# Eight-core recommendation tower: the first dense product computed with the gathered rows stationary, started on half rows

## What was changed

n1 is computed as the other stages are: X stationary, weights moving, one accumulator for each of the two fields. Its result is copied out by ScalarE, turned by a "hidden" fill (four transposes for each field and half, sixteen in all), and ScalarE applies the bias (a value per partition after the transposes) and the rectifier to the turned blocks, then copies the high part; VectorE writes the low part. The two first rows are gathered as four half rows, first halves first. The first product starts on two blocks of field 0's first half; units 0 and 1 are walked field by field. Three units are loaded ahead of the gathers rather than two, the rest follow the first half row; the pair gathers wait for the split of unit 7 rather than unit 2. Three more warm-up matmuls follow the first transposes.

```diff
-L_NOT, L_PAIR, L_REST, L_FROM = 0, NOTS, SLOTS, SLOTS + F
+L_NOT, L_PAIR, L_REST, L_FROM = 0, 2 * NOTS, NOTS + SLOTS, NOTS + SLOTS + F
-EARLY = {(0, 3): 2, (1, 1): 3}
+EARLY = {(0, 0): 2, (0, 1): 3}
-TURNED = ("n1",)
-BIAS_AT = 1
+BIAS_AT = 5
-WARM_UPS = 28
+WARM_UPS, MORE_WARM_UPS = 28, 3
+ROWS_FIRST = [(0, (0,)), (1, (0,)), (0, (1,)), (1, (1,)), (2, (0, 1)), (3, (0, 1))]
 FILLS = (
-    [Fill(-1, -1, "row", 0, 0), Fill(-1, -1, "row", 0, FB), Fill(-1, -1, "row", 1, 0, blocks=2)]
-    + [Fill(0, 0, "row", 1, 2, blocks=2), Fill(0, 2, "row", 1, FB)]
+    [Fill(-1, -1, "row", 0, 0, blocks=2), Fill(-1, -1, "row", 0, 2, blocks=2)]
+    + [Fill(0, 0, "row", 1, 0), Fill(0, 1, "row", 0, FB), Fill(1, 1, "row", 1, FB)]
+    + [from_stage("hidden", AT["n1", 1] + 2, 1, X_HID[0], 0, "n1", 0), from_stage("hidden", AT["n1", 1] + 3, 0, X_HID[1], 0, "n1", 1)]
+    + [from_stage("hidden", AT["n2", 0], 0, X_HID[0], 1, "n1", 0), from_stage("hidden", AT["n2", 0], 1, X_HID[1], 1, "n1", 1)]
-PAIRS_FROM = 2
+PAIRS_FROM = 7
-    first = {0: [], 1: list(range(4, SPLIT + 2)), n1_end - 1: [], n1_end: [n1_end + SPLIT - 1, n1_end + SPLIT]}
+    first = {0: [], 1: [4, 5], 2: [], 3: [6, 7], 4: [8, 9]}
...
             load(1)
-
-            sp.wait_ge(row_in[0], 16)
-            for u in range(2, RAW):
+            load(2)
+
+            sp.wait_ge(half_in[0][0], 16)
+            for u in range(3, RAW):
                 load(u)
...
-            pool.wait_ge(lists_ready, 1)
-            for s in range(NOTS):
-                gather(rows[:, s, :], tables, L_NOT + s, row_in[s])
-
-            pool.wait_ge(lists_ready, 2)
+            half_rows = tables.rearrange("r (h c) -> (r h) c", h=2)
+            for c in range(2):
+
+                pool.wait_ge(lists_ready, c + 1)
+                for s in range(NOTS):
+                    gather(rows[:, s, c * COLS:(c + 1) * COLS], half_rows, L_NOT + c * NOTS + s, half_in[c][s])
+
+            pool.wait_ge(lists_ready, 3)
...
-            def turned_products(i, j, unit):
...
+            def open_sum(ps, unit):
+
+                slot = unit.slots[0]
+                pe.wait_ge(fill_hi, 1)
                 for d in range(unit.chunks):
+                    for part in range(2):
+                        pe.matmul(ps, X[:, slot, unit.k0 + d, 0, :], wsp[:, 0, part, d * COLS:(d + 1) * COLS],
+                                  start=d == 0 and part == 0, stop=False)
+
+                pe.wait_ge(fill_lo, 1)
+                for d in range(unit.chunks):
+                    pe.matmul(ps, X[:, slot, unit.k0 + d, 1, :], wsp[:, 0, 0, d * COLS:(d + 1) * COLS],
+                              start=False, stop=False)
...
             for n, f in fills_at(-1):
                 fill(n, f)
+            warm_up(fill_ps[3], MORE_WARM_UPS)
...
+                elif f.kind == "hidden":
+
+                    act.wait_ge(ident_in_sem, 16)
+                    kept = staged[:, STAGED_FILLS.index(n) % STAGED, :]
+                    for b in range(FB):
+                        cols, chunk = slice(b * P, (b + 1) * P), f.k0 + b
+                        ins = act.activation(kept[:, cols], ps[:, cols], ACT.Relu, bias=ident[:, P + chunk:P + chunk + 1])
+                    ins.then_inc(hidden, 1)
+
+                    act.wait_ge(hidden, STAGED_FILLS.index(n) + 1)
+                    act.activation(hi, kept.rearrange("p (b x) -> p b x", x=P), ACT.Copy).then_inc(fill_hi, 1)
...
                     if STAGES[i][0] == "n1":
-                        read_turned(u, i, r)
+
+                        act.wait_ge(unit_done, u + 1)
+                        act.activation(staged_for(act, i, r), bank(i, r)[:, :], ACT.Copy).then_inc(act_read, 1)
...
-                dve.tensor_copy(lists[:, L_NOT:L_PAIR], slot_row[:, 0:NOTS]).then_inc(lists_ready, 1)
+                for c in range(2):
+                    dve.tensor_scalar(lists[:, L_NOT + c * NOTS:L_NOT + (c + 1) * NOTS], slot_row[:, 0:NOTS],
+                                      2.0, float(c), ALU.mult, ALU.add).then_inc(lists_ready, 1)
```

More of the change, by code:

```diff
@@ L119 @@
        Fill(AT["t2", 0], -1, "whole", X_T1, WHOLE_FROM, STAGE_NO["t1", 0], 1, 2)])
-STAGED_FILLS = [n for n, f in enumerate(FILLS) if f.kind in ("relu", "mean", "whole")]
+STAGED_FILLS = [n for n, f in enumerate(FILLS) if f.kind in ("hidden", "relu", "mean", "whole")]
 SUM_FILLS = [n for n, f in enumerate(FILLS) if f.kind == "sum"]
@@ L139, in splits_after @@
 def splits_after(unit):
-    n1_end = AT["n2", 0] - 1
-    first = {0: [], 1: list(range(4, SPLIT + 2)), n1_end - 1: [], n1_end: [n1_end + SPLIT - 1, n1_end + SPLIT]}
+    first = {0: [], 1: [4, 5], 2: [], 3: [6, 7], 4: [8, 9]}
     return first.get(unit, [unit + SPLIT] if unit + SPLIT < UNITS else [])
@@ L165, in read_by_act @@
 def read_by_act(stage):
-    return STAGES[stage][0] in TURNED + ("n2", "t1")
+    return STAGES[stage][0] in ("n1", "n2", "t1")
 def read_count(stage, result):
     return sum(SUMS[i] for i in range(stage) if read_by_act(i) == read_by_act(stage)) + result + 1
[L175 to L179, removed]
 def tower(nc, tables, units, bias_rows, and_bias_row, late_bias, dense, numbers, ident_in, y_dram):
@@ L203, in tower @@
         dense_sp = sb("dense_sp", [DSTACK, DCOLS], f32r)
-        ident = sb("ident", [P, P + len(TURNED) * KC])
+        ident = sb("ident", [P, P + KC])
         num_sb = sb("num_sb", [P, NUMBERS], i32)
@@ L221, in tower @@
         y_rows = sb("y_rows", [P, Y_TILE])
-        bias_raw = staged[0:BSTACK, :, :].rearrange("p a b -> p (a b)")[:, 0:COLS + BIASES]
+        bias_raw = pair[0:BSTACK, :, :].rearrange("p a b -> p (a b)")[:, 0:COLS + BIASES]
         zeros = X[:, X_WARM, :, :, :].rearrange("p a b c -> p (a b c)")
@@ L241, in tower @@
         cleared = sem("cleared")
-        row_in = [sem(f"row_in{s}") for s in range(SLOTS)]
+        half_in = [[sem(f"half_in{c}{s}") for s in range(NOTS)] for c in range(2)]
+        row_in = {s: sem(f"row_in{s}") for s in range(NOTS, SLOTS)}
         rem_in, rem_steps = sem("rem_in"), sem("rem_steps")
@@ L249, in tower @@
         and_bias_in, and_relu = sem("and_bias_in"), sem("and_relu")
-        turned_hi, turned_lo = sem("turned_hi"), sem("turned_lo")
+        hidden = sem("hidden")
         y_cleared, y_ready, y_turned, y_out = sem("y_cleared"), sem("y_ready"), sem("y_turned"), sem("y_out")
@@ L258, in wait_read @@
             engine.wait_ge(act_read if read_by_act(i) else dve_read, read_count(i, r))
[L260 to L266, removed]
         def staged_for(engine, i, r):
@@ L271, in staged_for @@
             if e >= STAGED:
-                engine.wait_ge(fill_done, STAGED_FILLS[e - STAGED] + 1)
+                engine.wait_ge(fill_lo, STAGED_FILLS[e - STAGED] + 1)
             return staged[:, e % STAGED, :]
@@ L285, in _ @@
             load(1)
-            sp.wait_ge(row_in[0], 16)
-            for u in range(2, RAW):
+            load(2)
+            sp.wait_ge(half_in[0][0], 16)
+            for u in range(3, RAW):
                 load(u)
-                if u == 3:
-                    sp.dma_start(bias_raw, bias_rows).then_inc(bias_in, 16)
+            sp.dma_start(bias_raw, bias_rows).then_inc(bias_in, 16)
             for u in range(RAW, UNITS):
@@ L298, in _ @@
                 if u == DENSE_IN_AT:
+                    sp.wait_ge(bias_split, 1)
                     sp.dma_start(dense_raw, dense).then_inc(dense_in, 16)
@@ L326, in _ @@
                 gather(rows[:, s, :], tables, L_PAIR + s - NOTS, row_in[s])
-            pool.wait_ge(lists_ready, 3)
+            pool.wait_ge(lists_ready, 4)
             pool.wait_ge(w_hi, UNPAIRED_FROM + 1)
@@ L346, in fill @@
                 if f.kind == "row":
-                    pe.wait_ge(row_in[f.slot], 16)
+                    pe.wait_ge(half_in[f.k0 // FB][f.slot], 16)
                 elif f.kind == "field":
@@ L372, in warm_up @@
                     pe.matmul(ps[:, :], zeros[:, 0:P], zeros[:, P:P + COLS], start=True, stop=True)
-            def turned_products(i, j, unit):
-                u = FIRST_UNIT[i] + j
-                s0, s1 = unit.slots
+            def open_sum(ps, unit):
+                slot = unit.slots[0]
+                pe.wait_ge(fill_hi, 1)
                 for d in range(unit.chunks):
[L379 to L415, removed]
+                    for part in range(2):
+                        pe.matmul(ps, X[:, slot, unit.k0 + d, 0, :], wsp[:, 0, part, d * COLS:(d + 1) * COLS],
+                                  start=d == 0 and part == 0, stop=False)
@@ L442, in _ @@
                     begun = [True]
-                for j, unit in enumerate(stage_units):
-                    u = FIRST_UNIT[i] + j
+                order = ROWS_FIRST if i == 0 else [(j, range(len(x.slots))) for j, x in enumerate(stage_units)]
+                for j, sums in order:
+                    unit, u = stage_units[j], FIRST_UNIT[i] + j
                     for n, f in fills_at(u, -1):
@@ L448, in _ @@
                     pe.wait_ge(w_split, u + 1)
```

(22 more changed lines are left out.)

## What the kernel has to compute

```python
e = jnp.stack([tbl_f[ids[:, f]] for f in range(8)], axis=1)        # (1024, 8, 1024)
x_not = e[:, not_idx]                                              # two fields
t = tanh(relu(x_not @ Wn1 + bn1) @ Wn2 + bn2)                      # n1, n2: 1024x1024
iv = e.at[:, not_idx].set(t)
# a1/a2 on two pairs of fields, o1/o2 on one pair: relu([v0, v1] @ W1 + b1) @ W2 + b2
z = (and_out.sum(1) + or_out.sum(1) + unpaired_fields_sum) / count
h = relu([z, dense] @ W_top1 + b_top1); h = relu(h @ W_top2 + b_top2); y = h @ W_top3
```

## Baseline

| | before |
|---|---|
| median of 3 runs (lowest, highest) | 171.08 us (170.71, 177.84) |
| profiled execution, its own time | 171.75 us |
| its span, slowest core (core 0) | 169.8 us |
| spans of cores 1 to 7 | 167.6 to 168.4 us |
| PE / PEld / DVE / ACT / POOL busy, share of the span | 96 / 82 / 71 / 57 / 16 % |
| share of the chain that ended last: PE / DMA / issue / DVE | 90 / 5 / 1 / 1 % |
| weights wraw<-units | 69 transfers of 512 KB, 7.4 us median to landing |
| rows<-tables (indirect) | 8 gathers, 10.9 us median to landing |

### Its profile

One profiled execution on the slowest core, in us unless ns is written; L12 is line 12 of the kernel. 1 busy time (PEld: TensorE's weight loads), 2 busy tenths in 40 slices (PEclk: granted clock), 3 DMA queues, 4 the chain that ended last, 5 costly groups with the idle time before them and its releaser, 6 DMA issues.

```text
span 169.8 us, 2331 instructions; the slowest of 8 cores (167.6 to 169.8 us)
## 1 busy us (share of the span) xinstructions
PE 162.3 (96%) x859; PEld 138.9 (82%) x859; DVE 120.4 (71%) x159; ACT 97.6 (57%) x117; POOL 26.4 (16%) x21
## 2 busy tenths in 40 slices
PE   6958999999999999999999999999999999999983
PEld 5838999998888888888888888888888888888982
DVE  4462488772667875965668996888975699999721
ACT  3341677627836547446476975675442597778430
POOL 2500187000404014253130500000000000000000
PEclk9997899999999999999999999999999999999999
DMA  6889999999998998764658799999999767993000
GB/s 116 253 221 249 304 318 327 339 321 312 345 291 258 279 341 297 232 206 132 229 150 211 177 250 342 335 327 308 360 347 337 219 228 243 300 315 142 2 4 0
DMA packets 13010, 42.31 MB, mean 249 GB/s; under 512 B 2607, under 2 KB 2735, under 8 KB 12998
## 3 DMA queue, kind: packets, MB, share of 16 engines
q1 hardware_dynamic: 10694, 37.96, 69.6%
q0 software_dynamic: 2304, 4.20, 10.6%
HBM read 46.34 MB, written 0.00 MB: 273 GB/s over the span
## 4 chain that ended last, share of the span: by engine, by line
PE 90%; DMA 5%; issue 1%; DVE 1%; POOL 1%; ACT 0%; POOLq 0%; DVEq 0%
PE acc_ps L481 23%; PE acc_ps L479 23%; PE acc_ps L480 23%; PE fill_ps L361 6%; PE acc_ps L399 4%; PE acc_ps L398 4%; PE acc_ps L397 4%; DMA rows<-tables,lists 4%; DMA num_sb<-numbers 1%; PE acc_ps L367 1%; POOL rows L312 1%; PE acc_ps L473 1%; PE acc_ps L415 1%; PE acc_ps L394 0%; PE acc_ps L395 0%
## 5 line engine op out<-in xcount | busy, mean ns | idle before, releaser
L673 DVE TENSOR_TENSOR wsp<-wraw,wsp 128x1024 fp32r<-128x1024 f32 x69 | 83.2, 1223 | 24.3 <-ACT wsp L497 20.6
L497 ACT ACTIVATE wsp<-wraw 128x1024 fp32r<-128x1024 f32 x69 | 72.3, 1058 | 35.6 <-PE acc_ps L481 22.1
L479 PE MATMUL acc_ps<-wsp,X 128*128 128x512 f32 (+1 forms) x178 | 69.3, 389 | 0.0
L481 PE MATMUL acc_ps<-wsp,X 128*128 128x512 f32 (+1 forms) x178 | 67.6, 380 | 0.0
L480 PE MATMUL acc_ps<-wsp,X 128*128 128x512 f32 (+1 forms) x178 | 67.5, 379 | 0.0
L481 PEld LDWEIGHTS acc_ps<-wsp,X 128*128 128x128 f32 x178 | 33.5, 188 | 6.4
L480 PEld LDWEIGHTS acc_ps<-wsp,X 128*128 128x128 f32 x178 | 33.6, 189 | 5.9
L479 PEld LDWEIGHTS acc_ps<-wsp,X 128*128 128x128 f32 x178 | 33.5, 188 | 5.8
L312 POOL DMA_INDIRECT rem<-tables,lists x8 | 15.5, 1933 | 50.7 <-DMA rem<-tables,lists 35.8
L512 ACT ACTIVATE X<-fill_ps 128x512 fp32r<-128x512 f32 (+1 forms) x22 | 12.4, 567 | 18.4 <-PE fill_ps L361 18.4
L690 DVE TENSOR_TENSOR X<-fill_ps,X 128x512 fp32r<-128x512 f32 (+1 forms) x19 | 12.5, 661 | 9.0 <-ACT X L512 8.8
(11 more groups left out here) (77 smaller groups left out, 64.3 us busy)
## 6 DMA issues: line engine op xcount, KB each, us to landing
wraw<-units SPq DMA_DIRECT2D x69, 512.0 KB, 7.4
late<-late_bias SPq DMA_DIRECT2D x1, 640.0 KB, 8.2
and_bias<-and_bias_row SPq DMA_DIRECT2D x1, 512.0 KB, 8.0
pair<-dense SPq DMA_DIRECT2D x1, 324.0 KB
staged<-bias_rows SPq DMA_DIRECT2D x1, 141.1 KB
rows<-tables,lists POOLq DMA_INDIRECT x8, 10.9
rem<-tables,lists POOLq DMA_INDIRECT x8, 7.5
ident<-ident_in SPq DMA_DIRECT2D x1, 68.0 KB
```

The costliest lines, as they stand in the source:

```text
L479: pe.matmul(ps, xhi, whi, start=not begun[r], stop=False)
L481: mm = pe.matmul(ps, xhi, wlo, start=False, stop=end)
L497: act.activation(wsp[:, u % SPLIT, 0, :], wraw[:, u % RAW, :], ACT.Copy).then_inc(w_hi, 1)
L673: dve.tensor_tensor(wsp[:, u % SPLIT, 1, :], wraw[:, u % RAW, :], wsp[:, u % SPLIT, 0, :].bitcast(f32), ALU.subtract).then_inc(w_split, 1)
```

## Forecast, written ahead of the run

TensorE was taken to bound the kernel from the first product on. Core 3's terms, -1.0 + 0.2 + 0.9, gave +0.1 us; the slowest core at 167.8 us plus 1.95 us gave 169.7 us, range 168.2 to 171.3.

## Timing with the edit

Change in run time: +1.8%.

The changed kernel takes 174.6 us (median of 4 executions, 173.57 to 175.9), the kernel before 171.62 us in the same comparison (171.08 us in the earlier three executions). The ratio is 1.0176, 95% interval 1.0122 to 1.023: slower, though the interval leaves open whether by more than 2%. All ratios leave out executions in which the cores of a die ran several per cent longer at a lower clock, such as the one of 177.84 us, so a ratio need not be the quotient of the two medians beside it. 169.7 us was forecast, with 171.3 us as the upper end of the range.

The account below looks back on a forecast made before the run.

Parts of the forecast that it names:

- the prediction's sum: Core 3: start 1.0 us earlier, n1 0.2 us longer, n2 0.9 us longer; in all +0.1 us.
- the earlier start: Core 3's first product was to start near 12.1 us rather than 13.1 us, 1.0 us gained.
- From the first product on, the kernel is bound by TensorE: From the first product on, TensorE sets the time: PE 96% busy, with 90% of the chain of waits.
- the case it set aside: Loads, gathers and ScalarE leave PE waiting after the first product; the sum gave this no time.
- n1 takes 24.1 us, n2 0.9 us more, and with the earlier start core 3 ends 0.1 us later: On core 3, n1 goes from 23.9 to 24.1 us, n2 gains eight transposes, the start comes 1.0 us earlier.
- the other side: TensorE stalls about 1 us on each hidden fill, some core draws the low clock: 174.8 us; over 2% slower, 0.06.
- The half rows land before the warm-ups end: At the start, the gathered half rows arrive before the 28 warm-ups end, near 11.0 us on core 3.
- Half rows and warm-ups take away the idle time and the low clock behind it, and the slowest core ends like core 3: Most of core 0's idle wait and its low clock go at the start; the slowest core ends at 167.8 us.

Follow-up runs that it names:

- the later comparison: The changed kernel, unedited, measured again on another chip against the kernel before: 175.76 us, ratio 1.0137.
- The start part by itself: Kernel before, n1 form kept, with half-row gathers, three units ahead, pair gathers after unit 7's split, three more warm-ups: 173.57 us against 173.53.

## Afterwards

### Why the prediction was wrong

The kernel became slower by 1.8% (174.6 against 171.62 us, ratio 1.0122 to 1.023) where 169.7 us, a little faster, was forecast.

**Main cause.** Computing n1 with the rows stationary makes n2 depend on a chain that was not there: copy out, TensorE transposes, bias and rectifier, high copy, low half. Its links stand behind other work in the program order of ScalarE and VectorE. From the first product to the second half of n2 ("the stretch") the kernel took 35.3 us before and 39.4 us after, on every core at full clock (mean granted clock 0.997 or more), 4.1 us more. Of these:

- 1.3 us was VectorE's register loads, 3.2 us of sequencer work that stood just ahead of the last two low halves. With these loads moved to after unit 2, the stretch fell to 38.1 us, all of it in the first half of n2 (from 14.2 to 12.9 us).
- 0.7 us went when three more things were moved together: the hidden fills of n1's first half one unit earlier, VectorE's count terms (1.1 us of tiny operations ahead of a low half) to unit 10, and the split of unit 3 behind the last row fill. The stretch fell to 37.4 us and the first half of n2 to 12.3 us. The share of each was not measured.
- 2.1 us stays. 1.1 us is TensorE work by the prediction's sum: 0.2 us in n1, where fourteen more transposes inside it are nearly paid for as 96 wide matmuls replace 192 narrow ones, and 0.9 us for eight transposes in the first half of n2. The other 1.0 us lies in n1. In the changed kernel PE stood 0.3 us at 15.2 us and 0.4 us at 20.6 us on core 3; the second is a wait for the low half of a row fill, and with the split of unit 3 moved it was 0.2 us (on core 4), yet n1 went from 25.2 to 25.1 us only. What makes up the rest of the 1.0 us, and how much of it can be had, stays open.

In the first profile the earlier start gives 0.8 us back (median first product at 12.56 us after 13.37), so that the spans should rise by about 3.3 us; the median core went from 167.9 to 171.3 us. In the later comparison the cores at full clock went from 168.8 to 171.7 us, and in its profile the first product started at 13.32 us (median).

**From the first product on, the kernel is bound by TensorE; loads, gathers and ScalarE matter only if they leave PE waiting.** The frame was right, and the case it set aside is what happened. The rest of the program behind the first half of n2, 119.3 us, did not move.

**n1 takes 24.1 us, n2 0.9 us more, and with the earlier start core 3 ends 0.1 us later.** This is the step that failed. It summed TensorE's instructions, and in the first half of n2 it was exact for them: with the four things above moved, that half took the 12.3 us that 11.4 + 0.9 gives. But it set all waits of the new form to nothing. The changed kernel took 1.1 us more than the sum in n1 (25.2 us) and 1.9 us more in the first half of n2 (14.2 us). The hole in VectorE was in the trace of before, 2.6 us of "issue" in front of a split on core 3 and on core 0, where it cost nothing. The prediction did name the other side, about 1 us on each hidden fill together with a low clock, 174.8 us, but held a loss of over 2% for remote (0.06). The measured 174.6 us is near it, partly by luck: it was 3.0 us over the sum rather than about 4, 1.1 of them in n1, and the low clock was on 3 of 32 core spans.

**The half rows land before the warm-ups end.** Wrong on seven of eight cores of the first profile. PE could begin to transpose them at 10.8 to 11.9 us, while in the kernel before it transposed whole rows from 10.3 to 11.1 us on. The third weight unit, issued ahead of them, is what held them up: with two units loaded ahead the half row was there before the warm-ups ended on all eight cores, and the product started 1.0 us earlier, at 11.58 us. Five of the eight then lost 1.2 to 2.8 us in the stretch, as unit 2 landed late (at 18.2 us on core 3), and the kernel stayed 1.0% over the one before (1.0058 to 1.0146). The start on core 3 came out at 11.98 us for the forecast 12.1 us only because two errors cancelled: its warm-ups ended at 9.7 us rather than 11.0, and the rows came late.

**Half rows and warm-ups take away the idle time and the low clock behind it, and the slowest core ends like core 3.** Half right. The link is real: with seven more warm-ups, which left at most 1.33 us of the wait, none of 80 core spans had the low clock and the kernel took 174.35 rather than 175.76 us on the same chip. But the change left the idle wait, up to 2.1 us in its profiled execution, as the half row came late. So low-clock cores stayed: 3 of 32 core spans in the first comparison, 7 of 32 in the second (the kernel before: 24 of 104 there). In the changed kernel they ended about 2 us behind the others. The start part by itself, on the old form of n1, left the time where it was: 173.57 against 173.53 us, ratio 0.9982 to 1.007. There the first product came no earlier (13.42 us, 13.37 before), and 27 of 80 core spans had the low clock.

### What to carry to other kernels

A form that adds a chain through other engines has to be priced by the queues it enters, not by its own instructions: for each link, look at what stands ahead of it in program order on that engine, with sequencer work (register loads, value reads) and strings of tiny operations counted in. A hole marked "issue" in an engine off the path is a cost that waits for its first customer. And one more transfer put ahead of the one that starts the kernel can delay it, here by about 1 us; check the landing of the first transfer before counting on a smaller one to be earlier.

### What the runs showed of the hardware

Six register loads from SBUF kept VectorE's sequencer for 3.2 us (41.7 to 44.9 us), about 0.5 us each: nearly the time of five low halves (0.69 us each).

The granted clock of TensorE fell on single cores after the wait for the first row, and came back as n1 went on. In the changed kernel's second profiled execution the cores whose TensorE had been idle for 1.93, 2.10 and 2.83 us, right after some 8 us of warm-ups, were granted 0.57 to 0.60 between 12 and 16 us, so mostly the lower level of 1.2 GHz, and 0.98 to 1.00 from 16 to 20 us. Each ended about 2 us later than its neighbours at the full 2.4 GHz. The five others, idle for 0.41 to 1.85 us, kept the full clock. The wait alone doesn't decide it: in the first profiled execution a core kept the full clock after 2.11 us, and with two units loaded ahead a core kept it through a wait of 2.18 us inside n1, with 1.00 granted from 16 to 24 us. The Trainium skill, "TensorE: Matmul & The Clock Gate", section "Part 1: The HAM clock gate (the "warmup" mystery)", says that an array that has been idle is clocked at 1.2 GHz and a busy one at 2.4 GHz. The trace agrees, with these granted clocks.

The first gather of half the bytes was no faster than that of whole rows, as long as one more 512 KB load was issued ahead of it: on core 3 it took 5.98 us from its issue to its landing, and 4.60 us with two loads ahead rather than three. On core 0 the half row took 7.38 us, and the whole row, in the kernel before, was being transposed 6.0 us after its issue.
